# Decoder kernel on one core: periodic lists for the interleave of the two streams, and no table load by hand on ScalarE

### Which function is being tuned?

```python
def _L0_attn_ref(x, W_in, conv_w, conv_b, W_xproj, D, W_out):
    xb, z = split(einsum('bld,ed->ble', x, W_in))
    xc = _silu(conv_b + sum(conv_w[:, k] * xpad[:, k:k + L, :] for k in range(4)))
    Bm, Cm, rest = split(einsum('bld,ed->ble', xc, W_xproj))
    delta = jax.nn.softplus(rest)
    y = (delta * xc * einsum('bls,bls->bl', Bm, Cm)[..., None] + D * xc) * _silu(z)
    return einsum('bld,ed->ble', y, W_out)
...
x = _layernorm(x + L0_attn(x))            # the block above
x = _layernorm(x + L0_xattn(x, ctx))      # 16 heads of 64, 77 keys, softmax
x = _layernorm(x + L0_ffn(x))             # shared experts, and 2 of 8 routed ones
x = _layernorm(x + L1_attn(x))            # 16 heads of 16, rotary, softmax
x = _layernorm(x + L1_xattn(x, ctx))
x = _layernorm(x + L1_ffn(x))             # attention masked by a similarity to a guide
```

### What was edited?

The strings become lists with one entry for every step that stream 1 takes in one batch. Entry k tells how many steps of its own batch stream 0 has taken ahead of step k of stream 1, and the same list is used for all four pairs of batches. The counts are near the old ones but not the same. As the lead of stream 0 over stream 1 ahead of a step of stream 1: for TensorE in FIRST it was 4, 7 and 12 steps at steps 0, 24 and 36 and is now 5, 7 and 12; for GpSimd in SECOND it was 5 steps at step 28 and is now 2 steps behind. The load of the set with Exp and Ln is no longer written; the compiler's own pass places what loads it finds needed. The work itself, its buffers and its semaphores stay as they are.

```diff
 FIRST = {
-    "PE": "4100081000200401060200020131131202201001020000001003100072010003003050300030022202114200012000000000...
+    "PE": [5, 5, 5, 5, 5, 13, 14, 14, 14, 14, 15, 15, 17, 18, 19, 21, 21, 21, 25, 29, 29, 30, 30, 31, ...
...
 SECOND = {
...
-    "POOL": "20014002400232000002012000215000002302400003301000201041000020103041400002600000011342100100100013000402700000006003a0ac496e",
+    "POOL": [2, 2, 2, 6, 7, 7, 9, 14, 14, 14, 15, 19, 19, 20, 20, 20, 20, 20, 20, 20, 22, 22, 23, 23, 23, 23, 23, 23, 26, 30, 32],
 }
 LAST = {
-    "PE": "11021111112020203112100110131011111111020312050100101011111110202032410100010111111111020202120bm358",
-    "ACT": "11120111210202030011131020103001114011001300111g559e",
-    "DVE": "120021111012302003013302200000111120002111113017210000000021110111112004014500010000021120110030122001310010",
+    "PE": [1, 2, 4, 5, 6, 7, 8, 9, 10, 12, 14, 14, 16, 16, 17, 17, 19, 20, 22, 22, 22, 23, 25, 25, 26],
+    "ACT": [1, 2, 5, 5, 6, 7, 8, 8, 11, 11, 11, 12, 15],
+    "DVE": [1, 4, 4, 4, 6, 7, 8, 9, 11, 11, 15, 15, 15, 16, 16, 17, 20, 20, 20, 21, 25, 26, 26, 26, 27, 31, 31],
 }
...
-def in_turn(first, second, ahead):
-
-    for n in ahead:
-        for _ in range(int(n, 36)):
+def in_turn(first, second, after):
+
+    n, done = len(after), 0
+    for j in range(4 * n):
+        want = n * (j // n) + after[j % n]
+        while done < want:
             next(first, None)
+            done += 1
         next(second, None)
     for _ in chain(first, second):
         pass
...
                 copy(v.Bc[0:16, :], st.ps[32:48, 0:256]).then_inc(sig.up(b, "B"), 1)
                 yield
-                if b % 2 == 0:
-                    act.preload_act_table_set("natural_log_exp_and_others")
                 for h in range(2):
                     act.wait_ge(*pe_.at(b, f"p{h}"))
                     act.activation(v.tAf[:, 512 * h:512 * h + 512], bank(st, 2 + h), ACT.Abs).then_inc(sig.up(b, f"abs{h}"), 1)
```

More of the change, by code:

```diff
@@ L42 @@
 FIRST = {
-    "PE": "410008100020040106020002013113120220100102000000100310007201000300305030003002220211420001200000000010310007100102100407010101202110303410000210000000100310007010020213006020002012303001410120212010002328",
-    "ACT": "222003202100032400702200100011001000003022002320125000030330330001001100000001121013111300400230312400040000000001000222001210401212032126010020001020041aa0",
-    "DVE": "33200102415200000000201503001010120010240000013200102432310000000210500014001004002030000103200104331220000000120510001202020210310000103201004331310000000102600002102110c120500336",
@@ L46 @@
-    "POOL": "13124100100030202020222010100023300200034000002020322031100010003503",
+    "PE": [5, 5, 5, 5, 5, 13, 14, 14, 14, 14, 15, 15, 17, 18, 19, 21, 21, 21, 25, 29, 29, 30, 30, 31, 31, 31, 32, 36, 39, 41, 41, 45, 45, 47, 48, 48, 48, 48, 49, 51, 51, 51, 51, 51, 51, 52, 52, 52, 52, 52, 52],
+    "ACT": [3, 4, 5, 6, 6, 9, 11, 12, 12, 15, 16, 16, 16, 19, 22, 23, 24, 30, 30, 30, 33, 36, 36, 36, 36, 36, 37, 37, 38, 38, 39, 39, 39, 39, 39, 40, 40, 40, 40],
+    "DVE": [3, 6, 7, 7, 7, 9, 9, 11, 15, 19, 19, 22, 23, 23, 23, 23, 23, 23, 23, 23, 24, 25, 26, 31, 31, 34, 34, 34, 35, 35, 35, 37, 37, 37, 39, 43, 43, 44, 46, 46, 46, 46, 46, 46, 48],
@@ L47 @@
+    "POOL": [1, 4, 5, 8, 9, 11, 13, 13, 13, 13, 13, 13, 15, 16, 16, 16, 16],
 }
 SECOND = {
-    "PE": "103110111120202022403105102110121000220620001201020000010000211101111101111112020223005003005111000005204030200021200000010002102101012011111120202240004102502002000312400060010021000001000021020111110111111202022601013300220000020362100201001220000010000b5000",
-    "ACT": "02310011220330033012232020000300020000100040110011012113000033411006241030000000100030011010200122001130014031411031331001200000000010105001001210111220210602113007201000020000000006303024",
@@ L51 @@
-    "DVE": "1302100003111500112000123331000020151011011300006100000000601000140020000211150130000012331300002005201020000041220200003030102001112100011115120100001143310000003500003300020402010000005020001303010001111120000006114313000002160111000020006300000030b04793",
-    "POOL": "20014002400232000002012000215000002302400003301000201041000020103041400002600000011342100100100013000402700000006003a0ac496e",
+    "PE": [1, 3, 3, 4, 6, 6, 7, 8, 9, 10, 11, 12, 14, 14, 16, 16, 18, 20, 24, 25, 25, 26, 28, 32, 33, 34, 35, 35, 38, 39, 39, 39, 39, 39, 40, 41, 44, 46, 47, 50, 51, 51, 55, 56, 56, 57, 58, 58, 59, 60, 60, 60, 60, 60, 60, 60, 60, 60, 61, 61, 63, 65, 65, 66, 68],
@@ new lines @@
+    "ACT": [0, 2, 3, 5, 6, 6, 7, 8, 10, 13, 13, 15, 15, 18, 19, 20, 22, 24, 24, 26, 27, 31, 36, 36, 37, 37, 37, 38, 38, 38, 38, 38, 40, 40, 41, 41, 41, 41, 41, 41, 41, 45, 45, 46, 47, 48, 48],
+    "DVE": [0, 7, 8, 8, 8, 9, 9, 9, 9, 10, 11, 12, 13, 18, 19, 21, 22, 22, 22, 22, 22, 22, 23, 24, 28, 31, 34, 35, 35, 35, 35, 35, 36, 36, 37, 42, 43, 44, 46, 46, 47, 48, 49, 49, 49, 50, 51, 55, 55, 55, 55, 58, 58, 58, 58, 58, 59, 60, 63, 64, 65, 65, 65, 68],
+    "POOL": [2, 2, 2, 6, 7, 7, 9, 14, 14, 14, 15, 19, 19, 20, 20, 20, 20, 20, 20, 20, 22, 22, 23, 23, 23, 23, 23, 23, 26, 30, 32],
```

### What does the profiler show before the change?

The page is one execution under the profiler, slowest core; times in us unless marked ns, Lnnn a source line. Parts: engine busy times, 40 slices in busy tenths (PEclk is TensorE's granted clock), DMA queues, the critical chain, the costliest instruction groups (busy, mean ns, idle before and its releaser), DMA issues.

```text
span 1506.4 us, 27778 instructions
## 1 busy us (share of the span) xinstructions
PE 1319.4 (88%) x11854; PEld 1094.8 (73%) x11854; DVE 976.2 (65%) x1785; ACT 628.5 (42%) x791; POOL 424.6 (28%) x405
## 2 busy tenths in 40 slices
PE   6899999999989999997799789969978957878786
PEld 6788888898878889995387558737755845556463
DVE  3776768777675447777565946766583656566674
ACT  6455355453543336652334145333424530523413
POOL 5140120301324735665023512712330340000000
PEclk9999999999999999998699899989989976978989
DMA  9370210101062207862001100200100030101000
GB/s 304 122 244 30 48 35 18 45 22 50 1 231 71 88 25 257 277 223 83 1 1 52 54 1 18 75 14 1 45 33 1 2 126 1 44 29 44 2 16 15
DMA packets 46138, 103.33 MB, mean 69 GB/s; under 512 B 4336, under 2 KB 26480, under 8 KB 45120
## 3 DMA queue, kind: packets, MB, share of 16 engines
q1 hardware_dynamic: 42944, 93.18, 18.7%
q0 software_dynamic: 3072, 8.39, 1.8%
HBM read 64.79 MB, written 36.77 MB: 67 GB/s over the span
## 4 chain that ended last, share of the span: by engine, by line
PE 67%; DVE 22%; ACT 5%; issue 3%; POOL 2%; DMA 1%; SPq 0%; POOLq 0%; DVEq 0%; ACTq 0%
DVE sm L1831 10%; PE ps L813 9%; PE ps L115 7%; PE ps L117 7%; PE ps L116 7%; PE ps L1272 4%; PE ps L1266 4%; PE ps L130 4%; PE ps L1011 4%; PE ps L135 4%; PE ps L131 3%; PE ps L995 3%; DVE m L1820 3%; PE ps L1247 2%; DVE m L1828 2%
## 5 line engine op out<-in xcount | busy, mean ns | idle before, releaser
L1444 ACT ACTIVATE m<-ps 128x1024 f32<-128x1024 f32 (+4 forms) x208 | 165.5, 812 | 282.1 <-PE ps L117 113.1
L1831 DVE TENSOR_REDUCE sm<-ps 128x8 f32<-128x2048 f32 (+1 forms) x128 | 192.8, 1533 | 53.9 <-PE ps L1247 32.2
L1444 ACT ACTIVATE r<-ps 128x512 fp32r<-128x512 f32 (+1 forms) x159 | 100.5, 639 | 248.5 <-PE ps L813 137.1
L2475 POOL TENSOR_SCALAR sm<-sm 128x2 f32<-128x2 f32 x40 | 8.7, 218 | 693.4 <-DVE sm L1849 693.4
L1820 DVE TENSOR_TENSOR r<-ps,r 128x512 fp32r<-128x512 f32 (+1 forms) x159 | 116.0, 738 | 127.2 <-ACT r L1444 126.5
L1694 ACT ACTIVATE m<-ps 128x2048 f32<-128x2048 f32 x64 | 119.5, 1877 | 146.6 <-PE ps L1266 146.6
L813 PE MATMUL ps<-cst,m 128*77 128x128 f32 (+2 forms) x1024 | 138.6, 279 | 23.8 <-DVE m L2247 6.2
L813 PEld LDWEIGHTS ps<-cst,m 128*77 128x77 f32 (+2 forms) x1024 | 115.5, 147 | 49.9 <-issue 15.7
L1247 PE MATMUL ps<-m 32*128 32x256 f32 x1024 | 101.3, 529 | 35.1 <-DVE sm L1831 32.0
L2502 POOL TENSOR_TENSOR m<-m,sm 128x616 f32<-128x616 f32 x64 | 77.0, 1216 | 125.2 <-DVE sm L1987 125.1
L1247 PEld LDWEIGHTS ps<-m 32*128 32x128 f32 x1024 | 63.5, 253 | 66.7 <-DVE sm L1831 54.8
(11 more groups left out here) (321 smaller groups left out, 3595.7 us busy)
## 6 DMA issues: line engine op xcount, KB each, us to landing
raw<-wu_dram SPq DMA_DIRECT2D x20, 768.0 KB, 5.4
keep_dram<-m SPq DMA_DIRECT2D x8, 768.0 KB, 3.7
m<-keep_dram SPq DMA_DIRECT2D x8, 768.0 KB, 4.4
xs_dram<-gsq SPq DMA_DIRECT2D x2, 2944.0 KB, 17.1
ys_dram<-m SPq DMA_DIRECT2D x23, 256.0 KB, 3.2
room<-wu_dram SPq DMA_DIRECT2D x7, 768.0 KB, 5.6
rt<-xs_dram SPq DMA_DIRECT2D x16, 256.0 KB, 3.6
w1raw<-w_dram SPq DMA_DIRECT2D x1, 3840.0 KB, 12.0
```

Source lines behind the costliest of these rows:

```text
L1444: return act.activation(o, i, ACT.Copy)
L1831: return dve.tensor_reduce(o, i, AX.X, op, **kw)
```

### How fast was the old version?

| | |
|---|---|
| median of 3 runs | 1508.29 us (1506.86 to 1513.41) |
| profiled execution, own time | 1508.29 us |
| its span | 1506.4 us |
| mean granted clock of TensorE | 0.935 of full speed |
| TensorE matmul busy | 1319.4 us (88%) |
| VectorE busy | 976.2 us (65%) |
| ScalarE busy | 628.5 us (42%) |
| GpSimd busy | 424.6 us (28%) |

### What did the forecast say?

The prediction took TensorE's queue to bound all three interleaved stages. It summed 1508.3 + 5 (table loads) + 12 (orders) to about 1525 us, with a range from 1502 to 1550 us.

### What happened to the run time?

Slower: a run takes 1.1% more time than it did.

The kernel after the change takes 1524.74 us (median of 4 runs, 1523.82 to 1525.7) against 1507.57 us before in the same comparison (4 runs, 1503.03 to 1513.41). The ratio is 1.0109, with a 95% interval of 1.009 to 1.0128: 17 us slower.

The account below looks back on a forecast made before the run.

Parts of the forecast that it names:

- 5 us for the table loads: In FIRST, extra table loads add 20.5 us of ScalarE, of which 5 us was predicted to reach TensorE.
- 10 us for the orders of SECOND and LAST: In SECOND and LAST, one list for four pairs adds a tenth of some 100 us of missing TensorE work.
- 2 us for the order of FIRST: In FIRST, one list for four pairs can't follow what differs between them; predicted to add 2 us.
- a quarter of the loads: In FIRST, the estimated share of 20.5 us of extra ScalarE loads that reaches TensorE: +5 us.
- a tenth of TensorE's idle time: In the last 500 us, TensorE lacks some 100 us of work; a tenth of that is added, 10 us.
- The count of the loads: In FIRST, up to six loads a pair in place of two, 16 more, 20.5 us of ScalarE.
- The order terms: New lists only move waits: 10 us for SECOND and LAST plus 2 us in FIRST, 12 us slower.
- The strongest other way: Steadier lead in LAST and SECOND cuts maxima waits a tenth, loads hide: 1498 us; faster by over 0.5% had chance 0.15.

### Why the prediction came near the time, and where its steps missed

The prediction was 1525 us, made of 5 us for the table loads, 10 us for the orders of SECOND and LAST, and 2 us for the order of FIRST. The kernel took 1524.74 us. The total was near, but two of the steps that led to it were wrong. The shares in it, a quarter of the loads and a tenth of TensorE's idle time, were guesses that no row bore out, so that the total came this near is luck.

**The cause.** The slowdown of 17 us comes from three places. Without the written table load alone the kernel took 1516.37 us against 1509.90 (+0.50%). With the new lists in the last stage alone it took 1516.84 us against 1509.90 (+0.42%). The new lists of the first stage make up the rest, some 4 us by difference (anything from none to 8), since all new lists together gave +0.68% and those of SECOND alone gave 0.00%; they were not tried by themselves. Within their intervals the parts add: 0.50% and 0.68% against 1.09% measured.

**The count of the loads was right but for one.** The prediction said six loads a pair in place of two, as Exp and Ln may get different sets. The trace after has 8 loads for Exp, 8 for Ln, 4 for SiLU and 4 for the cross attention, and none for the gate's tanh, which had one before: 15 more in all and not 16. The Trainium skill, "ScalarE: Activation LUTs", section "Table sets: the hidden batching unit", says that one set holds both functions and saves the second load; the trace agrees, with 4 written loads before in place of 20 for Exp and Ln.

**How the loads reach TensorE was wrong.** The prediction had a quarter of their 20.5 us seep through over the whole stage. With the load written for batch 0 alone, twelve of the sixteen extra loads were still there and the kernel was at 0.9999 of before (0.9983 to 1.0015). So most of the cost sits in the first pair. Its path is seen in the trace: two loads push ScalarE's copy of the cross attention's weights from 3.06 to 5.93 us behind the Abs; GpSimd's 4.5 us split of those weights waits for the copy; the layer norm's power waits behind the split in GpSimd's order; VectorE's wait for it goes from 1.15 to 3.76 us, and TensorE's from 3.4 to 6.0 us. The Trainium skill, "TensorE: Matmul & The Clock Gate", section "Architectural detail: the array is 16× 32×32, not 1× 128×128", calls GpSimd's queue strictly first in, first out within each of its cores; the trace agrees, with the power's input ready at 74.17 us and the power at 76.87 us, right behind a split that ran from 72.40 us for 4.50 us.

The two middle pairs took the loads in ScalarE's idle time: their lengths stayed within 0.1 us. The last pair of the stage did not. There VectorE waits 1.51 us for the Ln, and TensorE is idle for 7.5 us in place of 5.9 between the SiLU of batch 7 and the gate, in both kernels that have the loads there. From the Abs of batch 1 to the SiLU of batch 2, TensorE's idle time grew from 4.4 to 7.7 us. The two places make 4.9 us, where the timed runs give 6.5 us (0.32% to 0.68%); the rest is within the noise.

**The order terms were near in sum and wrong in place.** The prediction gave SECOND and LAST 10 us together, through TensorE's wait for VectorE's maxima. In SECOND the new lists cost nothing (ratio 1.000). Over that stage the wait was 18.1 us before, 18.5 us with its new lists alone and 14.1 us in the kernel after. In LAST it did not grow either: 14.2 us with the new lists against 13.9. The idle share of TensorE, from which the 10 us were drawn, is large in both stages and said nothing about which of them is touchy to a new order. LAST alone carried 6 to 7 us. FIRST, put at 2 us, was at some 4 us by difference.

**In LAST the timed runs point at the tail of each batch, and that is not shown.** The old strings let stream 0 run up to 5 steps further ahead on TensorE while stream 1 comes to its rounding, output projection and layer norm, and let it finish early in the last pair. With the new lists TensorE reaches the projection too soon and stands: 4.6 us of waiting in place of 0.3. With the old leads restored in the tails alone, the kernel was at 1.0010 of before (0.9993 to 1.0028), against 1.0042 (1.0021 to 1.0062) with the new lists throughout. But its runs had a mean granted clock of 0.9326 against 0.9308, which by an estimate from the spread of the runs hides 1.4 us. In its trace TensorE still waited 9.2 us for Exp in place of 4.5, and from the first Exp of SECOND to the end it was idle for 142.9 us, as with the new lists (142.5) and not as before (139.2). So the new lists in LAST cost 6 to 7 us; how much of it the tails carry and how much the middle stays open, and the last pair was not tried apart from the others.

The end of the kernel after, TensorE's timeline, shows two of the waits for the projection, the longest among them:

```profile
1519.98 0.39 PE L130 MATMUL ps<-wph,r 128*128 128x256 f32 x1 [0.78 <-DVE r L1821]
...
1524.05 0.39 PE L130 MATMUL ps<-wph,r 128*128 128x256 f32 x1 [1.93 <-DVE r L1821]
```

Here both streams are at their last projection, and TensorE has nothing of another batch to put between.

**The strongest other way** was that a steadier lead would cut the waits for maxima and end at 1498 us. In the kernel after, that wait did shrink in SECOND, from 18.1 to 14.1 us, but the kernel was 17 us slower; with SECOND's lists alone it did not shrink (18.5 us), and the time was that of before.

### What carries over to other kernels?

An extra load or delay on an engine that is half idle costs little until critical work waits behind it: here the two middle pairs hid eight loads of 1.283 us, the last pair let 1.6 us through, and the first, where one-off work (a weight split) stood in another engine's order ahead of a layer norm, let 3.3 us through. Look for such places, and not at the engine's mean share. A written load of the joint set of two functions is worth most there; one out of four kept the gain within the noise. When an interleave is folded into one list for all rounds, try each stage by itself: the same fold cost nothing in one stage and 6 to 7 us in another, and TensorE's idle share did not tell which. The ends of a round and of the stage, where a stream has little else to put between, are the first place to look.

### What did the runs show of the hardware?

A table load takes 1.283 us in each of the 27 cases of the trace after, and it lengthens the chain by little more. With the strings of before, from the start of the Abs pair to that of the Exp pair it was 0.97 us without a load (61.44 to 62.41) and 2.40 us with one (64.49 to 66.89), so 1.43 us. The Trainium skill, "ScalarE: Activation LUTs", section "What ACT_TABLE_LOAD costs", adds a drain of some 1.38 us to each and states about 2.66 us a switch; the trace shows the next ACTIVATE 1.29 us behind the load's start, and the measurement decides.
